# Two-layer transformer on eight cores: VectorE's running softmax sums placed behind its evictions, residual and expert sums of the same step

### Which function is being tuned?

```python
def _L0_attn_ref(x, Wq, Wk, Wv, Wo):          # causal softmax attention, one head, d_k = 128
    logits = einsum('bqd,bkd->bqk', x @ Wq, x @ Wk) * 128 ** -0.5
    attn = softmax(where(causal, -inf, logits))
    return einsum('bqk,bkd->bqd', attn, x @ Wv) @ Wo
def _L0_ffn_ref(x, Wr, A, Bw):                # two of eight rank-64 experts, chosen by row 0
    gates = softmax(top-2 of x[:, 0, :] @ Wr.T)
    return x + einsum('be,belh->blh', gates, (x A) Bw)
def _L1_attn_ref(X, ...):                     # decay 0.99 ** (t - s), no softmax
    A = einsum('btc,bsc->bts', X @ W_Q, X @ W_K) * D
    return swapaxes(A @ (X @ W_V), -2, -1).reshape(B, T, C)
def _L1_ffn_ref(x, w_gate, w_up, w_down):     # int weights times 1/127, silu(gate) * up, down
    ...
x = layernorm(x + _L0_attn_ref(x))            # x: 4 x 4096 x 1024
x = layernorm(x + _L0_ffn_ref(x))
x = layernorm(x + _L1_attn_ref(x))
x = layernorm(x + _L1_ffn_ref(x))
```

### What does the change do?

In VectorE's program the block of running sums of step p moves from right behind the group's evictions to behind the reciprocals, the gate arithmetic, the residual and expert sums with their statistics, and the layer-norm biases of the same step. No operation is added or taken away; the other engines' programs stay as they are.

```diff
--- before.py
+++ after.py
@@ -999,19 +999,6 @@
             for p in range(NP):
                 for key in r_groups(p):
                     group(key)
-                for k, j in steps_at(p):
-                    n = first_step(k) + j
-                    q0 = max(0, 128 * (j - 4 * k))
-                    pr = pt[n % 4]
-                    v.wait_ge(ex_sb, n + 1)
-                    if j == 0:
-                        if k >= 2:
-                            m_ring.wait_filled(v, ("rs", k - 2))
-                        v.tensor_copy(acc[k % 2], pr).then_inc(acc_sb, 1)
-                    else:
-                        v.wait_ge(acc_sb, n)
-                        a = acc[k % 2][:, q0:512]
-                        v.tensor_tensor(a, a, pr[:, q0:512], OP.add).then_inc(acc_sb, 1)
                 for w in range(NW):
                     if p == DONE[w] + 2:
                         m_ring.wait_filled(v, ("rs", w))
@@ -1035,6 +1022,19 @@
                     for h in range(2):
                         if p == ln2_at(w, h):
                             neg_bias(nb2[:], mv2[:, :, 0], rs2[:], ln2_rs, 2 * w + h + 1, ln2_nb)
+                for k, j in steps_at(p):
+                    n = first_step(k) + j
+                    q0 = max(0, 128 * (j - 4 * k))
+                    pr = pt[n % 4]
+                    v.wait_ge(ex_sb, n + 1)
+                    if j == 0:
+                        if k >= 2:
+                            m_ring.wait_filled(v, ("rs", k - 2))
+                        v.tensor_copy(acc[k % 2], pr).then_inc(acc_sb, 1)
+                    else:
+                        v.wait_ge(acc_sb, n)
+                        a = acc[k % 2][:, q0:512]
+                        v.tensor_tensor(a, a, pr[:, q0:512], OP.add).then_inc(acc_sb, 1)
                 for i in range(4):
                     if p == LN3_0[i]:
                         ln3_sum(i)
```

### What does the profiler show before the change?

The page is one execution under the profiler, slowest core; times in us unless marked ns, Lnnn a source line. Parts: engine busy times, 40 slices in busy tenths (PEclk is TensorE's granted clock), DMA queues, the critical chain, the costliest instruction groups (busy, mean ns, idle before and its releaser), DMA issues.

```text
span 1096.8 us, 15925 instructions; the slowest of 8 cores (1089.2 to 1096.8 us)
## 1 busy us (share of the span) xinstructions
PE 1020.1 (93%) x4983; PEld 484.6 (44%) x5082; DVE 506.7 (46%) x928; ACT 413.2 (38%) x671; POOL 47.7 (4%) x68
## 2 busy tenths in 40 slices
PE   3878879899999999999999999999999999999997
PEld 1444434444444444444444444344444444444443
DVE  1364567685785859574462223423323323221123
ACT  2454265565654655554351113123312133221111
POOL 3002000000000000000204001000000000000000
PEclk9879969999999999999999999899999999999999
DMA  9966752914344853435869996313203031110001
GB/s 166 194 130 88 120 128 83 208 41 89 104 95 119 163 126 82 130 89 104 192 135 156 169 164 148 112 58 77 58 30 106 10 69 39 58 58 1 1 30 68
DMA packets 121876, 109.60 MB, mean 100 GB/s; under 512 B 80067, under 2 KB 96452, under 8 KB 121796
## 3 DMA queue, kind: packets, MB, share of 16 engines
q1 hardware_dynamic: 100596, 71.33, 24.8%
q0 software_dynamic: 21200, 37.24, 21.8%
HBM read 97.56 MB, written 25.17 MB: 112 GB/s over the span
## 4 chain that ended last, share of the span: by engine, by line
PE 75%; DVE 9%; issue 6%; DMA 4%; ACT 4%; DVEq 0%; POOL 0%; ACTq 0%; SPq 0%; another core or an unknown queue 0%; POOLq 0%
PE pb L636 26%; PE pb L652 13%; PE pb L556 9%; PE pb L578 4%; PE pb L588 4%; PE pb L563 3%; DMA arena<-xT 3%; DVE st L815 3%; PE pb L453 2%; DVE arena L910 2%; PE pb L441 2%; PE pb L583 2%; PE pb L544 2%; PE pb L402 2%; PE pb L570 2%
## 5 line engine op out<-in xcount | busy, mean ns | idle before, releaser
L636 PE MATMUL pb<-arena 128*128 128x512 bf16 x1506 | 331.7, 379 | 5.8 <-DVE arena L1053 3.8
L636 PEld LDWEIGHTS pb<-arena 128*128 128x128 bf16 x1536 | 149.7, 98 | 186.9 <-issue 7.5
L1053 DVE SCALAR_TENSOR_TENSOR arena<-pb,arena 128x512 bf16<-128x512 f32 x96 | 66.0, 691 | 233.5 <-PE pb L636 186.5
L652 PE MATMUL pb<-arena 128*128 128x512 bf16 x752 | 168.7, 384 | 3.8 <-DVE arena L977 2.9
L788 ACT ACTIVATE arena<-pb 128x512 bf16<-128x512 f32 x96 | 56.6, 597 | 224.8 <-PE pb L636 219.0
L556 PE MATMUL pb<-arena 128*128 128x512 bf16 x500 | 120.6, 381 | 1.2 <-DVE arena L822 0.6
L652 PEld LDWEIGHTS pb<-arena 128*128 128x128 bf16 x768 | 75.8, 99 | 96.0 <-issue 7.3
L815 DVE BATCH_NORM_STATS2 st<-arena 128x6 f32<-128x512 f32 x160 | 102.9, 685 | 10.2 <-DVE arena L928 2.8
L1014 DVE TENSOR_TENSOR arena<-arena 128x512 f32<-128x512 f32 (+2 forms) x136 | 87.0, 639 | 40.0 <-ACT arena L731 36.3
L731 ACT ACTIVATE arena<-pb 128x512 bf16<-128x512 f32 (+2 forms) x144 | 78.4, 556 | 25.0 <-PE pb L441 20.0
L556 PEld LDWEIGHTS pb<-arena 128*128 128x128 bf16 x512 | 49.9, 98 | 61.1 <-issue 3.4
(11 more groups left out here) (119 smaller groups left out, 871.6 us busy)
## 6 DMA issues: line engine op xcount, KB each, us to landing
arena<-x SPq DMA_DIRECT2D x32, 512.0 KB, 7.1
arena<-wgu POOLq DMA_DIRECT2D x23, 512.0 KB, 15.5
x2d<-arena SPq DMA_DIRECT2D x32, 256.0 KB, 2.4
y<-arena SPq DMA_DIRECT2D x15, 512.0 KB, 2.9
arena<-xT POOLq DMA_DIRECT2D x7, 1024.0 KB, 25.3
arena<-wdT POOLq DMA_DIRECT2D x3, 2048.0 KB, 68.9
od<-arena SPq DMA_DIRECT2D x32, 128.0 KB
arena<-od SPq DMA_DIRECT2D x16, 256.0 KB
```

What stands on the lines that cost most here:

```text
L636: mm = t.matmul(bank[:], wsb[:, ch, :], x3T[q % 2][:, ch, :], start=(ch == 0), stop=(ch == 7))
L652: mm = t.matmul(bank[:], hs[h][:, 128 * j:128 * (j + 1)], wd_blk[h // 8][:, h % 8, 512 * half:512 * (half + 1)], start=(h == 0), stop=(h = ...
```

### How fast was the old version?

| | us |
|---|---|
| median of 3 runs | 1097.69 (1096.59 to 1099.85) |
| profiled execution, its own time | 1098.41 |
| its span (slowest core; all: 1089.2 to 1096.8) | 1096.8 |
| TensorE matmul busy | 1020.1 (93%) |
| VectorE busy | 506.7 (46%) |
| ScalarE busy | 413.2 (38%) |

### Did it help?

Change in run time: +0.34%.

The changed kernel takes 1102.34 us in the median against 1098.69 us of the kernel before, 20 runs of each: a ratio of 1.0034, 95% interval 1.0027 to 1.0042, about 3.7 us slower. The forecast was 1095.4 us, faster. When the first four of the experiments were compared with the kernel before, the cores of one die had a lower clock in every run, so those four numbers are mean spans of the four cores of the other die.

The account below looks back on a forecast made before the run. The prediction took TensorE to set the pace, VectorE mattering only at PSUM banks not yet emptied. Gains of 2 us at residual sums and 0.3 us at the gates led from 1097.7 to about 1095.4 us, range 1090 to 1100.5.

Parts of the forecast that it names:

- VectorE matters only where TensorE waits for a PSUM bank that VectorE has not yet emptied: Whole change: TensorE, busy nearly always from 200 us on, sets the pace; only waits for unemptied banks count.
- The 2 us at the residual sums: After 215 us: eight TensorE waits, 5.4 us, each shortened by at most 0.7 us, about 4 us together; half taken.
- VectorE's work per step stays the same: Reason, with the sum now before the next step's evictions, for taking 2 us of about 4 us.
- The 0.3 us at the gates: Copy of expert gates: two sums move behind it, about 1.5 us; two earlier ones come after gate arithmetic, about 1.1 us.
- The way to a slower end: First windows: later sums hold back exponentials by about 3.5 us, passed to TensorE about twice, about 1103 us; slower 0.14.
- The range: Whole kernel: 1090 to 1100.5 us around the predicted 1095.4 us.

Follow-up runs that it names:

- the first four of the experiments: Against the kernel before: sums behind only in steps 0-22, +1.8 us; 23-31, -0.4; from 32, -1.3; all behind with window 2's row sums one step later, -0.3.

### Why was the prediction wrong?

**The main cause.** The forecast held that VectorE matters only where TensorE waits for a PSUM bank that VectorE has not yet emptied. That step failed. TensorE also waits for a result of VectorE: the finished running sum of a window, from which its matmuls called row sums make the denominators of the softmax. The kernel before already waited 2.2 us for one such sum on core 2; the forecast had no term for it. The change put the last two running sums of window 2, two of 144, behind one residual sum and two statistics, 0.74 + 1.29 us of VectorE. The last residual product of window 0, which the first layer norm needs, stands behind those row sums in TensorE's order. So TensorE waited 4.5 to 5.0 us instead of 1.0 to 2.7 us, then VectorE idled about 1.8 us for TensorE (core 2), and the layer norm came later: the stretch in which it falls, from the start of ScalarE's 17th exponential to that of its 25th, took 26.8 us instead of 24.0.

The whole change made the kernel 1.0034 slower (1.0027 to 1.0042). With these two sums alone behind, it took 1.0022 of the time before (1.0008 to 1.0037), about 2.4 us. With all sums behind but the row sums one step later, so that the residual product went first, the stretch took 24.7 us, and the mean span of four cores was that of the kernel before within the noise (-0.3 us, -1.5 to +0.9). The delay behind the row sums, 2.8 us, is the largest single term in the traces. That it is the larger part of the loss is less sure: with these two sums alone put back in front, the kernel still took 1.0025 (1.0016 to 1.0034). The mean span of all eight cores puts 2.1 us on the two sums (1.3 to 3.1) and 1.0 us on the rest (0.4 to 1.6).

**The 2 us at the residual sums: the mechanism was right, the account one-sided.** The forecast took half of about 4 us that TensorE could wait less for residual sums (by its own rows the most was 4.6 us, which changes little). From 215 to 830 us these waits did fall, from 5.4 to 4.2 us on core 2. What failed is the step "VectorE's work per step stays the same", by which the sum in front of the next step's evictions was given no price beyond the halving. It had one. Between ScalarE's 55th and 144th exponential the waits for residual sums fell by 0.1 to 1.0 us, core by core. The waits for the masking of the decay attention's `A` groups rose by 1.3 to 2.2 us, and those for the expert sums from 0.3 to 0.9 us. The waits for the evictions of its `O` groups rose from 0 to 1.8 us on cores 1 and 2, where this stretch lost over 3 us, and by no more than 0.5 us on the others. In the median the stretch lost 1.5 us net instead of gaining 2. Two of these waits, each of a matmul of an `O` group on core 2 that in the kernel before waited at most 0.25 us for the masking:

```profile
320.15 0.70 PE L583 MATMUL pb<-arena 128*128 128x512 bf16 x4 [0.88 <-DVE arena L830]
...
438.25 0.70 PE L583 MATMUL pb<-arena 128*128 128x512 bf16 x4 [0.64 <-DVE arena L830]
```

On VectorE the first of them has a running sum of the step before and a residual sum in front of the masking (L830) that it waits for:

```profile
317.90 0.67 DVE L1037 TENSOR_TENSOR arena<-arena 128x512 f32<-128x512 f32 x1
318.49 0.42 DVE L830 TENSOR_TENSOR arena<-pb,arena 128x256 bf16<-128x256 f32 x1
318.82 0.74 DVE L910 SCALAR_TENSOR_TENSOR arena<-pb,rinv,arena 128x512 f32<-128x512 f32 x1
319.48 0.28 DVE L830 TENSOR_TENSOR arena<-pb,arena 128x128 bf16<-128x128 f32 x1
```

**The 0.3 us at the gates did not come.** The forecast took it that the copy of the expert gates waits for the running sums in front of it, and counted these rightly: between the gate arithmetic and the copy VectorE spent 4.6 us on sums before and 4.2 us after (core 2). Yet the copy came 5.36 us behind the gate arithmetic instead of 5.17, on every core. The wait had moved: the matmul on TensorE that makes the copy's input came 4.9 us behind the gate arithmetic instead of 2.9 to 3.4, and now it was what the copy waited for. The forecast had overlooked the exponentials there: each overwrites the tile that the sum four blocks earlier has read. The sums of the first step of window 3 now stand behind the gate arithmetic, which itself waits for ScalarE. In the changed kernel ScalarE waited for them three times (the times in brackets; core 2, where it waited for no sum in the kernel before; on two other cores it had waited 0.85 and 0.20 us):

```profile
87.23 0.60 ACT L731 ACTIVATE arena<-pb 128x512 bf16<-128x512 f32 x1 [1.30 <-DVE arena L1033]
88.39 0.60 ACT L731 ACTIVATE arena<-pb 128x512 bf16<-128x512 f32 x1 [0.56 <-PE pb L441]
89.19 0.60 ACT L731 ACTIVATE arena<-pb 128x512 bf16<-128x512 f32 x1 [0.20 <-DVE arena L1037]
89.98 0.60 ACT L731 ACTIVATE arena<-pb 128x512 bf16<-128x512 f32 x1 [0.20 <-DVE arena L1037]
```

From the 27th to the 33rd exponential the changed kernel took 10.6 us instead of 9.1 in the median of the cores, though only 9.7 instead of 9.5 on core 2. From the 27th to the 41st, behind the load of the expert rows, it took 60.0 us instead of 60.9, with a scatter of several us. That this loss reaches the first expert product is not shown; that the load hides it is likely, but not shown either.

**The way to a slower end was named, with the right place and the wrong chain.** The forecast had later sums holding back exponentials in the first windows, about 3.5 us, passed on twice, to 1103 us. The place was right, but that the time of 1102.3 us came so near is luck: it came from another chain and from other places besides. With the row sums moved one step later and the sums left behind, the stretch lost only 0.7 us, so the exponentials were not what mattered: the reader of the finished sum was.

**The range.** It ended at 1100.5 us, about 1.8 us under what was measured.

**What stays open.** The traces put about 1.5 us on the later steps, from the 55th exponential on, in every kernel that has their sums behind. But with the later sums alone behind the time was 1.0008 (0.998 to 1.0035), and in an earlier comparison on four cores 1.3 us less than before (2.6 less to 0.0). With the last two sums of window 2 put back and all others behind it was 1.0025 (1.0016 to 1.0034), so the remainder costs something; how it divides between the gates and the later steps the times do not settle.

### What carries over to other kernels?

When work is moved back in an in-order engine's program, price first whoever waits for its last result, not its average one: list the readers on the other engines, and what stands behind each reader in that engine's order. A gain at the operations that move forward has to be set against the same engine's first evictions of the next step. And where a reader has slack, moving the reader one step later may remove the chain that the order of the sums only lengthens.

### What did the runs show of the hardware?

On core 2 TensorE was idle 4.5 us instead of 2.2 us in front of the row sums of window 2, and came back at the lower of its two levels. The granted clock and busy times there, before (the row sums ran from 64.58 us) and after (from 66.07 us); the columns are the stretch, its length, busy us and number of instructions of PE, PEld, DVE, ACT and POOL, the clock, the DMA share and GB/s:

```profile
64.50:65.60 1.10, 1.02 (x9) 0.99 (x9) 1.00 (x2) 1.10 (x1) 0.00 (x0) 1.00 0.70 115
```

```profile
66.00:68.00 2.00, 1.93 (x9) 1.83 (x10) 0.48 (x1) 0.00 (x0) 0.00 (x0) 0.50 0.20 33
```

At 1.00 (2.4 GHz) the eight small matmuls took 1.02 us, at 0.50 (1.2 GHz) 1.84 us: on this core 0.8 us of the loss at this place is the clock, not the wait. The length of the wait alone does not settle the level: in the kernel before, core 7 ran these matmuls in 1.84 us at 0.50 behind a wait of 2.6 us, and with the last two sums of window 2 alone moved, core 4 ran them in 1.02 us at 1.00 behind a wait of 3.1 us. The Trainium skill, in "PSUM — Partial Sum Buffer", section "Engine vs sequencer instructions", says that VectorE's queue is strictly first in, first out, and that matmuls start and complete in program order; by that rule both engines could only hand the delay on, and the traces agree: the 1.53 us of VectorE's idle time in front of the reciprocal is the row sums', and no residual product passed them.
